# Twelve of 26 tables looked up by matmul for every block, with a shorter ring of gathered rows and another order at the end

### What does this kernel compute?

```python
e = jnp.stack([tbl_f[ids[:, f]] for f in range(26)], axis=1)     # 2048 x 26 x 128
all_emb = jnp.concatenate([bottom_output[:, None, :], e], axis=1)  # 27 features
gram = jnp.einsum('bfd,bgd->bfg', all_emb, all_emb)
z = gram[:, TRIU_I, TRIU_J]                                      # 351 pairs
h = jnp.concatenate([z, bottom_output], axis=1)
h = relu(h @ W_top1 + b_top1)                                    # 479 -> 512
h = relu(h @ W_top2 + b_top2)                                    # 512 -> 256
y = h @ W_top3                                                   # 256 -> 1
```

### What does the change do?

Twelve tables are looked up for all four blocks, so there are 24 visits, twelve of them ahead of the first Gram products. 14 tables instead of 16 or 15 are gathered for each tile. The ring of gathered rows holds six groups instead of ten. The ids of the looked-up tables arrive as padded lines, laid out as they lie in the core's memory, where they were copied in runs of 147. The results of the second layer (`h2`) lie in the memory of `table_hi`, where they lay in that of `staged`. Of block 2 (`APART`) the second output half of layer 2 is computed after the last Gram product; the output step of a part comes behind the first layer-1 step of the next part; the pairs of the last block are loaded for tiles 0 and 1 after layer 1 of block 2, for tile 2 after its Gram products and for tile 3 at the end, and their split waits for layer 1 of the part before instead of its output.

```diff
-ONEHOT = [3, 4, 9, 13, 14, 17, 20, 21, 22, 23, 24]
-LOOKUPS = (10, 10, 11, 11)
+ONEHOT = [3, 4, 9, 13, 14, 17, 20, 21, 22, 23, 24, 25]
+LOOKUPS = (12, 12, 12, 12)
...
+ID_LINE = ID_ROWS * ID_PITCH
...
-ROWS_RING = 10
+ROWS_RING = 6
...
+APART = BLOCKS - 2
+
+def outputs_of(part, i):
+    return (i,) if part == APART else tuple(range(M2))
...
+    def begun(part):
+        return [("layer1", part, 0)]
+
+    def rest(part):
+        return [("layer1", part, m) for m in range(1, M1)] + [("layer2", part, 0)]
...
-            before += [[] for _ in range(LAYERS_AT[b] - LOOKUPS_AMONG[b])] + layers(b - 1) + [[("output", b - 1, 0)]]
+            before += [[] for _ in range(LAYERS_AT[b] - LOOKUPS_AMONG[b])] + layers(b - 1)
+            before += [[("output", b - 1, 0)]] if b - 1 != APART else []
...
+    steps += [("layer2", APART, 1)]
     for part in range(BLOCKS - 1, len(PARTS)):
-        steps += [step for place in layers(part) for step in place] + [("output", part, 0)]
-    return steps
+        steps += begun(part) + [("output", part - 1, 0)] + rest(part)
+    return steps + [("output", len(PARTS) - 1, 0)]
...
+        while step == ("layer2", APART, 0) and turns:
+            turn()
...
-PAIRS_AFTER["gram", TILES - 2, TILE_CHUNKS - 1] = (len(PARTS) - 2, 0, BLOCK_TILES - 1)
+PAIRS_AFTER["layer1", APART, M1 - 1] = (len(PARTS) - 2, 0, EARLY_TILES)
+PAIRS_AFTER["gram", TILES - 2, TILE_CHUNKS - 1] = (len(PARTS) - 1, EARLY_TILES, BLOCK_TILES - 1)
...
-        table_hi = sb("table_hi", [P, HIGH_RING, CHUNKS, D], F32R)
+        h2_and, table_hi = sb_as("h2", "table_hi", [P, HIGH_RING, CHUNKS, D])
...
-        h2 = [staged_and[:, :, :, 1 + m, :] for m in range(M2)]
+        h2 = [h2_and[:, m, 0:BLOCK_TILES].rearrange("p q (s t) -> p q s t", s=PACK) for m in range(M2)]
...
-                    sp.dma_start(ids_of(v, slice(0, P)), onehot_ids[i:i + 1, first:first + WIDTH].to_broadcast([P, WIDTH])
-                                 ).then_inc(wanted_landed[v % WANTED_RING], 16)
+                    sp.dma_start(to, of.to_broadcast([P, ID_LINE])).then_inc(wanted_landed[v % WANTED_RING], 16)
...
-                    dve.wait_ge(accumulated, FILL["output", last_on_tiles_of(part), 0] + 1)
+                    dve.wait_ge(accumulated, FILL["layer1", last_on_tiles_of(part), M1 - 1] + 1)
...
             def split_h1(part, m):
                 n = width(part)
+                if m == 0 and part:
+                    dve.wait_ge(accumulated, FILL["layer2", part - 1, M2 - 1] + 1)
...
-                elif kind == "layer2":
-                    dve.wait_ge(accumulated, FILL["layer2", x, M2 - 1] + 1)
-                    if x < BLOCKS - 1:
-                        split_bottom(x + 1)
+                elif kind == "layer2" and y == 0 and x < BLOCKS - 1:
+                    split_bottom(x + 1)
```

More of the change, by code:

```diff
@@ L220, in accumulations @@
         if kind == "layer2":
-            for m in range(M2):
+            for m in outputs_of(b, i):
                 number[kind, b, m] = len(number)
@@ L302, in dlrm_tower @@
         y_sb = y_and[:, 0:P]
-        wanted = sb("wanted", [P, WANTED_RING, ID_ROWS, ID_PITCH], I32)
+        wanted_lines = sb("wanted", [P, WANTED_RING, ID_LINE], I32)
+        wanted = wanted_lines.rearrange("p v (r n) -> p v r n", n=ID_PITCH)
         products = sb("products", [P, PRODUCTS_RING, HELD, GRAM, RUN])
@@ L407, in last_on_tiles_of @@
             return max(p for p in range(part) if PARTS[p][1] < PARTS[part][2] and PARTS[p][2] > PARTS[part][1])
-        LOADS_OF_SP = [2 * len(TRIPLES)] * (BLOCKS - 1) + [len(TRIPLES), SP_LOADS]
+        LOADS_OF_SP = [2 * len(TRIPLES)] * (BLOCKS - 1) + [len(TRIPLES), len(TRIPLES) + SP_LOADS]
         def columns_of(v, c):
@@ L481, in load_wanted @@
                     sp.wait_ge(act_chunk_ready, columns_made(ACT_COLUMNS, v - WANTED_RING))
-                first, n = blocks[0] * BLOCK, FIRST_ROWS * ID_RUN
+                line, n = blocks[0] // VISIT_BLOCKS, FIRST_ROWS * ID_PITCH
+                to, of = wanted_lines[:, v % WANTED_RING], onehot_ids[line, i:i + 1]
                 if v == 0:
[L484 to L487, removed]
+                    sp.dma_start(to[:, 0:n], of[:, 0:n].to_broadcast([P, n])).then_inc(first_ids_landed, 16)
+                    sp.dma_start(to[:, n:], of[:, n:].to_broadcast([P, ID_LINE - n])
                                  ).then_inc(wanted_landed[v % WANTED_RING], 16)
                 else:
-                    sp.dma_start(ids_of(v, slice(0, P)), onehot_ids[i:i + 1, first:first + WIDTH].to_broadcast([P, WIDTH])
-                                 ).then_inc(wanted_landed[v % WANTED_RING], 16)
+                    sp.dma_start(to, of.to_broadcast([P, ID_LINE])).then_inc(wanted_landed[v % WANTED_RING], 16)
             def load_bottom(b):
@@ L530, in load_pairs @@
                     sp.wait_ge(accumulated, FILL["layer1", last_on_tiles_of(part), M1 - 1] + 1)
-                for i in range(SP_LOADS if part == len(PARTS) - 1 else len(TRIPLES)):
+                for i in range(SP_LOADS if (part, first, end) == LAST_LOT else len(TRIPLES)):
                     load_triple(sp, b, first, end, i, pairs_landed[part % 2])
@@ L679, in layer1, with layer2 @@
                 last.then_inc(accumulated, 1)
-            def layer2(part):
-                fill, n = FILL["layer2", part, 0], width(part)
-                pe.wait_ge(acc_out, fill + M2 - ACC_RING)
+            def layer2(part, ms):
+                n = width(part)
+                pe.wait_ge(acc_out, FILL["layer2", part, ms[-1]] + 1 - ACC_RING)
                 at = [slice(m * P, (m + 1) * P) for m in range(M2)]
-                for k, m in [(k, m) for ks in (range(M1 - 1), (M1 - 1,)) for m in range(M2) for k in ks]:
+                for k, m in [(k, m) for ks in (range(M1 - 1), (M1 - 1,)) for m in ms for k in ks]:
                     if m == 0:
                         pe.wait_ge(h1_split, part * M1 + k + 1)
-                    last = product(acc[:, (fill + m) % ACC_RING, 0:n], w2_hi[:, k, at[m]], w2_lo[:, k, at[m]],
+                    last = product(acc[:, FILL["layer2", part, m] % ACC_RING, 0:n], w2_hi[:, k, at[m]], w2_lo[:, k, at[m]],
                                    h1_hi[:, k, 0:n], h1_lo[:, k, 0:n], k == 0, k == M1 - 1)
@@ L721, in _ @@
                 elif kind == "layer2":
-                    layer2(x)
+                    layer2(x, outputs_of(x, y))
                 elif kind == "output":
@@ L817, in relu1, with relu2 @@
                                      bias=b1_sb[:, m:m + 1]).then_inc(acc_out, 1)
-            def relu2(part):
-                for m in range(M2):
+            def relu2(part, ms):
+                for m in ms:
                     fill = FILL["layer2", part, m]
@@ L882, in _ @@
                 elif kind == "layer2":
-                    relu2(x)
+                    relu2(x, outputs_of(x, y))
                 elif kind == "output":
@@ L1023, in layer1_rows, with id_lines @@
     return at, len(inputs) // 2
+def id_lines(ids):
+    import numpy as np
+    ids = ids.reshape(len(ONEHOT), BLOCKS // VISIT_BLOCKS, VISIT_BLOCKS * BLOCK)
+    rows = np.pad(ids, ((0, 0), (0, 0), (0, WIDTH - VISIT_BLOCKS * BLOCK))).reshape(*ids.shape[:2], ID_ROWS, ID_RUN)
+    lines = np.pad(rows, ((0, 0), (0, 0), (0, 0), (0, ID_PITCH - ID_RUN)))
+    return lines.reshape(*ids.shape[:2], ID_LINE).transpose(1, 0, 2)
 def kernel(**inputs):
@@ L1038 @@
         "in_ids": a["ids"][:, GATHERED].reshape(TILES, P, NG).transpose(1, 0, 2),
-        "in_onehot_ids": np.pad(a["ids"][:, ONEHOT].T, ((0, 0), (0, WIDTH - VISIT_BLOCKS * BLOCK))),
+        "in_onehot_ids": id_lines(a["ids"][:, ONEHOT].T),
         "in_w1": w1,
```

### Where does the old version spend its time?

How to read it: one execution, slowest core, us unless ns; L and a number is a source line. 1 busy time by engine, 2 the same in 40 slices (tenths; PEclk the granted TensorE clock), 3 DMA queues, 4 the chain that set the end, 5 groups by cost and what they waited for, 6 DMA issues and landing times.

```text
span 373.5 us, 8525 instructions
## 1 busy us (share of the span) xinstructions
PE 340.6 (91%) x3422; PEld 280.2 (75%) x3422; DVE 235.6 (63%) x312; ACT 230.2 (62%) x298; POOL 261.2 (70%) x261
## 2 busy tenths in 40 slices
PE   6899999998799999999999996997886998699996
PEld 6688888876678778888788884776764787477886
DVE  1999999999488768898789925213141231622452
ACT  2799888887597777599989732447222355223322
POOL 5877788778777777777778777777777777770020
PEclk9899999999899999999999999999896999999999
DMA  7978786665967788988676559334585425423210
GB/s 175 249 215 211 220 249 187 193 188 167 301 163 220 219 244 331 296 245 229 207 208 207 154 151 344 105 98 111 127 305 174 100 73 145 119 50 90 66 22 2
DMA packets 48392, 66.86 MB, mean 179 GB/s; under 512 B 15862, under 2 KB 34848, under 8 KB 47841
## 3 DMA queue, kind: packets, MB, share of 16 engines
q1 hardware_dynamic: 40024, 49.32, 43.9%
q0 software_dynamic: 8064, 16.31, 16.5%
q10 hardware_dynamic: 264, 0.69, 0.6%
HBM read 52.36 MB, written 13.93 MB: 178 GB/s over the span
## 4 chain that ended last, share of the span: by engine, by line
PE 39%; POOL 31%; issue 12%; DMA 6%; ACT 6%; DVE 4%; SPq 1%; ACTq 0%; DVEq 0%
POOL rows L591 31%; PE acc L624 10%; PE acc L625 10%; PE acc L660 4%; PE acc L662 4%; PE acc L661 4%; PE gram L655 4%; PE turned L637 3%; DMA rows<-in_tbl,index 2%; DMA wanted<-in_onehot_ids 2%; DVE onehot L899 2%; ACT h L769 2%; ACT features L741 1%; ACT staged L823 1%; DVE pairs_lo L956 1%
## 5 line engine op out<-in xcount | busy, mean ns | idle before, releaser
L591 POOL DMA_INDIRECT rows<-in_tbl,index x248 | 257.9, 1040 | 77.2 <-issue 73.8
L899 DVE TENSOR_SCALAR onehot<-wanted,row_number 125x1029 fp32r<-125x1029 int32 (+3 forms) x137 | 151.1, 1152 | 19.0 <-PE acc L625 12.5
L624 PE MATMUL acc<-onehot,table_hi 125*128 125x512 f32 x336 | 135.7, 404 | 3.7 <-DVE table_lo L893 3.7
L625 PE MATMUL acc<-onehot,table_lo 125*128 125x512 f32 x288 | 114.8, 398 | 0.0
L624 PEld LDWEIGHTS acc<-onehot,table_hi 125*128 125x128 f32 x336 | 63.9, 190 | 18.6 <-DVE table_lo L893 4.2
L655 PEld LDWEIGHTS gram<-features 128*54 128x54 f32 x2048 | 60.4, 135 | 17.6 <-issue 14.6
L655 PE MATMUL gram<-features 128*54 128x52 f32 x2048 | 67.3, 221 | 6.0 <-DVE features L925 3.0
L625 PEld LDWEIGHTS acc<-onehot,table_lo 125*128 125x128 f32 x288 | 55.2, 192 | 12.3
L769 ACT ACTIVATE h<-wanted,row_number 125x1029 f32<-125x1029 int32 x42 | 48.8, 1162 | 23.1 <-PE acc L625 19.8
L637 PE MATMUL turned<-identity,rows 128*128 128x128 f32 x248 | 40.9, 289 | 14.6 <-DMA rows<-in_tbl,index 12.4
L741 ACT COPY features<-turned 128x512 f32<-128x512 f32 x64 | 39.1, 627 | 19.8 <-PE turned L637 18.5
(11 more groups left out here) (49 smaller groups left out, 289.1 us busy)
## 6 DMA issues: line engine op xcount, KB each, us to landing
wanted<-in_onehot_ids SPq DMA_DIRECT2D x20, 514.5 KB, 4.6
parked<-staged SPq DMA_DIRECT2D x32, 256.0 KB
table_raw<-in_tbl SPq DMA_DIRECT2D x17, 448.0 KB
looked<-parked SPq DMA_DIRECT2D x2, 2816.0 KB, 13.1
square<-products SPq DMA_DIRECT2D x62, 84.5 KB
rows<-in_tbl,index POOLq DMA_INDIRECT x248
looked<-parked SPq DMA_DIRECT2D x1, 2560.0 KB, 10.8
pairs<-in_tbl SPq DMA_DIRECT2D x3, 448.0 KB
```

Source lines behind the costliest of these rows:

```text
L591: pool.indirect_dma_start(out=rows[:, n % ROWS_RING, i, :], out_offset=None, in_=gathered[f], in_offset=bass.IndirectOffsetOnAxis(ap=index ...
L624: pe.matmul(to, table_hi[0:ROW_PARTS, v % HIGH_RING, c, :], of, start=(c == 0), stop=False)
L625: last = pe.matmul(to, raw_table(v, low=True)[0:ROW_PARTS, c, :], of, start=False, stop=(c == CHUNKS - 1))
L899: return dve.tensor_scalar(column[:, rows], ids_of(v, slice(0, ROW_PARTS))[:, rows], row_number[0:ROW_PARTS, c:c + 1], None, ALU.is_equal)
```

### How long did it take before?

| | |
|---|---|
| median of 3 runs | 373.5 us (372.74 to 378.07) |
| profiled execution, its own time | 375.3 us |
| its span | 373.5 us |
| TensorE matmuls busy | 340.6 us (91%) |
| VectorE busy | 235.6 us (63%) |
| ScalarE busy | 230.2 us (62%) |
| GpSimd busy | 261.2 us (70%) |
| mean granted TensorE clock | 0.976 |
| GpSimd gathers | 248 |
| DMA packets under 2 KB | 34,848 of 48,392 |

### Did it help?

Change in run time: +6.5%.

| | before | after |
|---|---|---|
| median of 10 runs each | 375.6 us (370.7 to 378.4) | 398.2 us (394.8 to 400.1) |
| ratio of the times | | 1.0655, 95% interval 1.0604 to 1.0707 |
| span of the profiled execution | 373.5 us | 395.8 us |
| TensorE matmuls busy, idle | 340.6, 32.9 us | 362.6, 33.2 us |
| GpSimd gathers | 248 | 224 |

The kernel became 6.5% slower. The ratio compares fast runs alone; four of the ten runs before were slower ones, over 1.5% above the fastest, and they count in the median of 375.6 us but not in the ratio. TensorE is busy 22.0 us longer, and its idle time has not shrunk at all.

What follows compares the result with a forecast made beforehand. TensorE and VectorE were taken to bound the kernel until the first Gram products, later the gathers pacing TensorE. 373.5 + 23.7 - 3.6 - 12.4 - 3 - 4 = 374.2, less some 2 us of idle: 372 us, range 363 to 382.

Steps and rivals of the forecast that it cites:

- Three visits of 7.9 us, 23.7 us in all: First stage: three added table visits, 7.9 us each, lengthen TensorE's work on the path, where nothing is idle, by 23.7 us.
- 24 transposes fewer, minus 3.6 us: TensorE: the transposes of the 24 removed gathers go, at 0.15 us each, saving 3.6 us.
- They stop being what TensorE waits for: minus 12.4 us: Later part: gathers end about 35 us earlier, so TensorE's 12.4 us of waits for gathered rows go.
- The clock, minus 3 us: TensorE from 280 to 320 us: without pauses for gathers its clock stays up, saving roughly 3 us.
- The short ring, charged nothing: Six row groups: gathers stall near the end of the first stage but keep about one tile in hand; cost nothing.
- The slow case of the forecast: Slow side: the short ring makes gathers late again, and the time is 384 us; chance of slower 0.14.
- The new order at the end, minus 4 us: Behind the last gather: new order fills waits for split pairs (3.3 us) and second-layer results (1.1 us), counted minus 4 us.
- The idle time not named by a wait, minus 2 us: Idle time around the waits, which the waits view does not name, probably shrinks by some 2 us.
- Fewer DMA packets are off the path: Padded id lines leave fewer DMA packets, off the path: no change in time.

### Why was the prediction wrong?

The forecast was 372 us with a range of 363 to 382; measured were 398.2 us, against 375.6 us before. Its mechanism in short: three more table visits cost TensorE 24 us, and most of that comes back, since the gathers they replace are what TensorE waits for later. The main cause of the outcome: the three visits cost what was forecast, and the gathers they replace gave nothing back. With the visits alone taken back (21 instead of 24, and so 248 gathers instead of 224) the changed kernel took 373.8 us, 1.0016 of the kernel before (0.9973 to 1.0059); with most of the gathering taken away instead (64 gathers for 224, the features of the other tables left out) it took 374.0 us, 0.9996.

- **Three visits of 7.9 us, 23.7 us in all: right.** The last lookup begins 23.9 us later (242.9 us against 219.0; in the changed kernel with 21 visits it was 222.0, so 20.9 us by that profile), and in the first stage TensorE again does 81 high-part matmuls in 40 us.
- **24 transposes fewer, minus 3.6 us: not seen as a term of its own.** TensorE's busy time rose by 22.0 us against 20.1 forecast; some of that is work stretched by the half clock. With few gathers, and no such stretching behind the lookups, it was 356.4 us, 15.8 above the kernel before, which had some stretched work itself (a clock of 0.96 behind its lookups).
- **"They stop being what TensorE waits for: minus 12.4 us": this is the step that failed.** TensorE waited 14.4 us for rows, and behind the last lookup late gathers cost up to 20.9 us (152.8 us against 131.9 in the run with 64 gathers, whose DMA traffic was lighter too). The forecast counted gathers over the whole kernel and moved their end about 35 us forward (24 gathers of 1.30 + 0.30 us are 38 us; at the 1.25 us of the later stages they are 30). In fact the last one was issued at 339.6 us, against 335.8 before. GpSimd could not use the time of the added visits to get ahead, since its lead is bounded: by the ring, and by four tiles of features. The order puts at most one transpose group in front of each visit, so twelve visits leave room for only twelve groups before the first Gram product; and from tile 4 to tile 15 the first group of every tile stands right where the features of the tile four before it come free. So GpSimd stood still for 45.6 us waiting for transposes, where it had waited 1.5 us.
- **The clock, minus 3 us: failed with it.** Waits of 1.3, 2.2, 1.4 and 7.7 us for rows, from 286 to 305 us, went with a granted clock of 0.50 from 290 to 310 us, which is the lower level of 1.2 GHz; the mean over the span fell from 0.976 to 0.961. The 10.1 us of busy time in those 20 us are, by an estimate from the halved clock, about 5 us of work at full clock. The Trainium skill, "TensorE: Matmul & The Clock Gate", in its Part 1 on the clock gate, gives 1.2 GHz for the idle state and 2.4 GHz for the busy one and says that activity lifts the engine out of the lower one. The trace agrees, with 32 Gram products in 1.74 us while the clock was down and in 1.04 us at 312 us, after layer work had kept the engine busy.
- **The short ring, charged nothing: the second miss.** In the changed kernel nine groups instead of six took the time from 398.2 to 385.6 us (ratios 1.0655 and 1.0326). But in the kernel before, six groups instead of ten changed nothing (0.999, 0.9949 to 1.0031). The ring costs only where GpSimd would otherwise be ahead. The slow case of the forecast, a short ring that makes the gathers late again at 384 us, was the right mechanism, but priced as if the other gains would stay: it put 12 us on the ring, and three groups of it measured 12.6 us.
- **A fixed order built on gathers that never stall: not foreseen.** The order counts a gather as done by a running sum that knows nothing of the ring. It put the transposes of the last four tiles between early Gram products, ahead of layers that could have been computed, and 13 chunks of Gram products behind the last transpose instead of four. With the ring put into that sum and nothing else changed, GpSimd stalled as long (45.3 us), but TensorE waited only 3.6 us for rows, and the time was 387.2 us (1.0390, 1.0317 to 1.0464). Ring and order remedy the same loss: together they gave 1.0401 (1.0330 to 1.0472).
- **The new order at the end, minus 4 us: mis-sized.** The waits for the split pairs and for the second-layer results fell from 4.4 to 2.1 us in the changed kernel. But with 21 visits the whole rest of the change, this order among it, came to 1.0016, and the wait for split pairs was still 3.0 us. Its part alone was not measured.
- **The idle time not named by a wait, minus 2 us: no.** Idle time went from 32.9 to 33.2 us.
- **Fewer DMA packets are off the path: held.** The changed kernel moves 15,214 packets fewer and is slower; with 21 visits it moves 15,917 fewer (32,475 in all) and is no faster than before.

Taken together, in spans of the profiled executions: plus 24.0 us up to the last lookup, minus 1.7 us behind it, where free gathers would have given minus 22.6 us (154.5 to 131.9). The forecast of 372 us was in effect that of a kernel whose gathers are free, which measured 374.0 us. What stays open is which part of the remaining 9 us (141.1 us with nine groups, 131.9 with few gathers) is still the ring and which the four tiles of features. With nine groups GpSimd's wait before the first Gram products (18.2 us from 60 to 112 us) was gone, but of its 27.1 us from 112 to 262 us 22.7 stayed. That points to the features, but is not shown: neither was lengthened further, as ten groups do not fit in memory beside twelve tables.

### What carries over to other kernels?

Work taken from a producer shortens the path only if the producer may run ahead in the time won: find the buffer that ends its lead (here a ring of rows and four tiles of features) and count work from the point where the consumer starts to wait for it, not over the whole kernel. A cut in a ring's depth that costs nothing in one balance of producer and consumer can cost 3% once the producer is the faster one, so try it in the balance in which it will be used. And where an order of work is fixed at build time from a model of arrival times, that model must know each limit of the producer; otherwise the consumer stands before late data with ready work behind it.

### What did the runs show of the hardware?

In the changed kernel the granted clock was down to 0.50 well before the long wait of 7.7 us, which began at about 297 us. Two transposes at 290.8 us already took 0.69 us, where two had taken 0.44 us at 281.1 us, at a clock of 1.00. What went before them were a wait of 1.3 us, 1.7 us of work, and a wait of 2.2 us. A gather on GpSimd took 0.94 us plus a pause of 0.30 us behind the lookups, but 1.30 us plus 0.30 us from 40 to 80 us of the kernel before, where VectorE was busy without a pause; what lengthens it there was not tested.
